# Expert blocks: the first layer's products with tokens stationary, its sums turned afterwards

**Trace summary.** How to read it: one execution, slowest core, us unless ns; L and a number is a source line. 1 busy time by engine, 2 the same in 40 slices (tenths; PEclk the granted TensorE clock), 3 DMA queues, 4 the chain that set the end, 5 groups by cost and what they waited for, 6 DMA issues and landing times. The chain is left out here.

```text
span 1942.6 us, 38560 instructions
## 1 busy us (share of the span) xinstructions
PE 1483.2 (76%) x12848; PEld 1195.8 (62%) x12849; DVE 1220.5 (63%) x2154; ACT 1007.3 (52%) x2308; POOL 393.2 (20%) x321
## 2 busy tenths in 40 slices
PE   4788876896348688888805999999999999964455
PEld 4467744775337667777703777777777777741344
DVE  5768755785656422222246777777777777659985
ACT  3566535664147444444404666666666666635441
POOL 1434324352261000000062000000000000005664
PEclk9878876876559889999956999999999999966777
DMA  4000010000355310011025223232223322210001
GB/s 138 17 10 25 17 64 17 22 21 9 120 174 174 107 42 32 30 32 32 30 82 148 57 51 64 62 73 50 50 59 65 72 51 42 42 46 1 1 1 38
DMA packets 111473, 105.03 MB, mean 54 GB/s; under 512 B 40277, under 2 KB 99794, under 8 KB 110754
## 3 DMA queue, kind: packets, MB, share of 16 engines
q1 hardware_dynamic: 108290, 96.36, 18.8%
q0 software_dynamic: 3072, 7.34, 1.2%
HBM read 50.74 MB, written 14.68 MB: 34 GB/s over the span
## 5 line engine op out<-in xcount | busy, mean ns | idle before, releaser
L739 DVE TENSOR_TENSOR a0h_pp_lo<-a0h_p,a0h_pp_hi 125x896 f16<-125x896 f32 x96 | 160.4, 1688 | 64.8 <-ACT a0h_pp_hi L825 64.5
L1764 PE MATMUL psum<-ident,a_p 112*125 112x112 f32 x768 | 143.5, 296 | 36.7 <-DVE a_pT_lo L1920 31.6
L1867 ACT ACTIVATE a_pT_hi<-psum 125x336 f16<-125x336 f32 x256 | 115.2, 450 | 107.6 <-PE psum L1764 106.7
L1494 DVE TENSOR_TENSOR m_h_lo<-m_xn,m_h_hi 128x512 f16<-128x512 f32 x70 | 48.5, 692 | 184.3 <-ACT m_h_hi L1432 184.3
L1920 DVE TENSOR_TENSOR a_pT_lo<-psum,a_pT_hi 125x336 f16<-125x336 f32 x256 | 129.6, 506 | 49.1 <-ACT a_pT_hi L1867 47.8
L1425 ACT ACTIVATE m_xn<-psum,m_b 128x128 f32<-128x128 f32 x280 | 79.8, 368 | 150.9 <-PE psum L1360 148.1
L1859 ACT ACTIVATE a_p<-psum,a_max 112x375 f32<-112x375 f32 x256 | 145.2, 567 | 5.9 <-issue 5.6
L1676 POOL TENSOR_TENSOR a_base<-xs,a_bo 112x256 f32<-112x256 f32 x16 | 13.6, 851 | 602.9 <-DVE xs L1947 602.9
L1779 PE MATMUL psum<-a_v_hi,a_pT_lo 125*112 125x64 f16 x768 | 135.6, 217 | 0.0
L1779 PE MATMUL psum<-a_v_lo,a_pT_hi 125*112 125x64 f16 x768 | 135.0, 216 | 0.0
L1779 PE MATMUL psum<-a_v_hi,a_pT_hi 125*112 125x64 f16 x768 | 131.1, 211 | 3.7 <-DVE a_on L1929 3.5
(11 more groups left out here) (310 smaller groups left out, 4992.5 us busy)
## 6 DMA issues: line engine op xcount, KB each, us to landing
a_kd<-a_kT_hi SPq DMA_DIRECT2D x128, 187.5 KB, 4.1
m_raw<-m_w_in SPq DMA_DIRECT2D x36, 512.0 KB, 4.0
a0h_vb<-a_v SPq DMA_DIRECT2D x16, 386.7 KB
a0kv_ctx<-ctx_in SPq DMA_DIRECT2D x16, 375.0 KB, 7.4
a_ctx<-ctx_in SPq DMA_DIRECT2D x16, 375.0 KB, 4.0
m_rows<-zeros SPq DMA_DIRECT2D x1, 4480.0 KB, 18.2
m_xn<-m_rows SPq DMA_DIRECT2D x35, 128.0 KB, 2.0
m_outs<-m_out SPq DMA_DIRECT2D x35, 128.0 KB, 1.7
```

The source lines that it names most:

```text
L739: v.tensor_tensor(unit_parts(pp[u], 1, k), pf[k % 2][:, :].rearrange("p (h q) -> p h q", q=NQ), unit_parts(pp[u], 0, k), ALU.subtract).the ...
L1494: v.tensor_tensor(hh[u][1][:, fs, 0:P], br[half].rearrange("p (f t) -> p f t", t=P), hh[u][0][:, fs, 0:P], ALU.subtract).then_inc(s["b_lo" ...
L1764: last = nc.tensor.transpose(ps_pt[:, t * NQ:(t + 1) * NQ], pf[h % P_BUFS][:, t * KW:(t + 1) * KW], g.ident[0:NQ, 0:NQ])
L1867: nc.scalar.activation(pT[h % 2][0][:, :], ps_pt, ACT.Copy).then_inc(s["p_hi"], 1)
```

**Timings so far.**

| what | value |
|---|---|
| time, median of 3 runs | 1949.26 us (1947.01 to 1954.13) |
| span of the profiled execution | 1942.6 us |
| expert blocks, first to last first-layer matmul | 684.1 to 967.0 us |
| PE busy over the span | 1483.2 us (76%) |
| DVE busy over the span | 1220.5 us (63%) |
| ACT busy over the span | 1007.3 us (52%) |
| 800 to 840 us: PE, ACT, DVE busy | 35.59, 19.06, 10.29 of 40 us |
| granted TensorE clock, 720 to 960 us | 1.00 |

**Computes.**

```python
gp = jax.nn.softmax(t @ Wg + bg, axis=-1)
vals, idx = jax.lax.top_k(gp, TOP_K)                     # TOP_K = 2
vals = vals / jnp.sum(vals, axis=-1, keepdims=True)
cw = jnp.zeros((T, E), t.dtype).at[jnp.arange(T)[:, None], idx].add(vals)
h = jax.nn.relu(jnp.einsum('td,edf->tef', t, W1) + b1)   # D = 256 -> FF = 1024, E = 8
eo = jnp.einsum('tef,efd->ted', h, W2) + b2
moe = jnp.einsum('te,ted->td', cw, eo).reshape(b, s, d)
dense = jax.nn.relu(x @ D1 + d1b) @ D2 + d2b
return rp[..., 0:1] * moe + rp[..., 1:2] * dense
```

**Change tried.** In the first layer of a block the tokens are the stationary operand and the weights move, 512 wide: 12 matmuls instead of 48, with the tokens on the partitions of the result. VectorE copies each half (128 x 512) from PSUM to SBUF as fp32, TensorE turns it by four 128x128 fp32 transposes into two other banks of PSUM, and ScalarE applies bias and ReLU from there as before. The second layer of block j - 1 is cut in two halves, the first ahead of the turning of block j and the second behind it; each half reads the number of the expert anew. VectorE's subtraction for block j moves into the next turn of the loop, and ScalarE's split of the next rows moves to the head of its turn.

```diff
@@ experts, TensorE @@
                     for half in range(2):
 
-                        wait(pe, s["b_relu"], 2 * (j - 2) + half + 1)
-                        for f in range(half * HALF_F, (half + 1) * HALF_F):
-                            i = 0
-                            for x, wt in terms:
-                                for k in range(DK):
-                                    last = nc.tensor.matmul(psum[:, 2 * u + half, (f % HALF_F) * P:(f % HALF_F + 1) * P],
-                                                            w1_part(wt, e, k, f), xbT[u][x][:, k, :],
-                                                            start=i == 0, stop=i == 3 * DK - 1)
-                                    i += 1
+                        wait(pe, s["b_raw"], 2 * (j - 1) + half + 1)
+                        i = 0
+                        for x, wt in terms:
+                            for k in range(DK):
+                                last = nc.tensor.matmul(psum[:, half, :], xbT[u][x][:, k, :],
+                                                        m.w1[wt][:, e, k * FF + half * BANK:k * FF + (half + 1) * BANK],
+                                                        start=i == 0, stop=i == 3 * DK - 1)
+                                i += 1
                         last.then_inc(s["b_up"], 1)
 
-                def block_down(j, u):
+                def turn_hidden(j):
+                    for half in range(2):
+                        pe.wait_ge(s["b_raw"], 2 * j + half + 1)
+                        for f in range(HALF_F):
+                            last = nc.tensor.transpose(psum[:, B_TURN + half, f * P:(f + 1) * P],
+                                                       h_raw[half][:, f * P:(f + 1) * P], g.ident[:, :])
+                        last.then_inc(s["b_turned"], 1)
+
+                def block_down(j, u, half):
                     e = expert_of(pe, j)
-                    pe.wait_ge(s["b_lo"], 2 * j + 2)
-                    wait(pe, s["b_out"], j - 1)
-                    for k in range(FT):
+                    pe.wait_ge(s["b_lo"], 2 * j + half + 1)
+                    if half == 0:
+                        wait(pe, s["b_out"], j - 1)
+                    for k in range(half * HALF_F, (half + 1) * HALF_F):
...
                 def body(j, u):
+                    begun = not (isinstance(j, int) and j == 0)
                     block_up(j, u)
                     if not is_last(j):
                         transposes(j + 1, 1 - u)
-                    if not (isinstance(j, int) and j == 0):
-                        block_down(j - 1, 1 - u)
+                    if begun:
+                        block_down(j - 1, 1 - u, 0)
+                    turn_hidden(j)
+                    if begun:
+                        block_down(j - 1, 1 - u, 1)
@@ ScalarE @@
                 def body(j, u):
+                    if not is_last(j):
+                        rows_hi(j + 1, 1 - u)
                     e = expert_of(act, j)
                     for half in range(2):
 
-                        wait_apart(act, s["b_up"], 2 * j + half + 1, s["passed"])
+                        wait_apart(act, s["b_turned"], 2 * j + half + 1, s["passed"])
...
-                                                        psum[:, 2 * u + half, f * P:(f + 1) * P], ACT.Relu,
+                                                        psum[:, B_TURN + half, f * P:(f + 1) * P], ACT.Relu,
@@ VectorE @@
+                def hidden_lo(j, u, half):
+                    dve.wait_ge(s["b_hi"], 2 * j + half + 1)
+                    fs = slice(half * HALF_F, (half + 1) * HALF_F)
+                    v.tensor_tensor(hh[u][1][:, fs, 0:P], br[half].rearrange("p (f t) -> p f t", t=P),
+                                    hh[u][0][:, fs, 0:P], ALU.subtract).then_inc(s["b_lo"], 1)
+
                 def body(j, u):
+                    begun = not (isinstance(j, int) and j == 0)
                     for half in range(2):
-                        dve.wait_ge(s["b_hi"], 2 * j + half + 1)
-                        fs = slice(half * HALF_F, (half + 1) * HALF_F)
-                        v.tensor_tensor(hh[u][1][:, fs, 0:P], br[half].rearrange("p (f t) -> p f t", t=P),
-                                        hh[u][0][:, fs, 0:P], ALU.subtract).then_inc(s["b_lo"], 1)
+                        if begun:
+                            hidden_lo(j - 1, 1 - u, half)
+                        dve.wait_ge(s["b_up"], 2 * j + half + 1)
+                        wait(dve, s["b_turned"], 2 * (j - 1) + half + 1)
+                        v.tensor_copy(h_raw[half], psum[:, half, :]).then_inc(s["b_raw"], 1)
                     if not is_last(j):
                         rows_lo(j + 1, 1 - u)
```

More of the change, by code:

```diff
@@ L1197, in experts @@
     names = ("w_hi", "w_lo", "up", "relu", "h_hi", "h_lo", "down", "biased", "added", "scattered",
-             "b_transposed", "b_x_hi", "b_x_lo", "b_up", "b_relu", "b_hi", "b_lo", "b_down", "b_out", "combined", "measured", "passed", "b2")
+             "b_transposed", "b_x_hi", "b_x_lo", "b_up", "b_raw", "b_turned", "b_relu", "b_hi", "b_lo", "b_down", "b_out", "combined", "measured", "passed", "b2")
     s = {n: g.sem("m_" + n) for n in names}
@@ L1202, in experts @@
     UP_BANKS, RELU_BUFS = 4, 4
-    B_DOWN, B_T = 4, 6
+    B_DOWN, B_T, B_TURN = 4, 6, 2
     HALF_F = FT // 2
@@ L1217, in experts @@
         xbT = [pair(g, tmp, f"m_xbT{u}", [P, DK, P]) for u in range(2)]
+        h_raw = [m.raw[i][:, 0:HALF_F * P] for i in range(2)]
         s["fetched"] = [g.sem(f"m_fetched{i}") for i in range(4)]
@@ L1373, in block_down @@
                                                     start=k == 0 and i == 0, stop=k == FT - 1 and i == 2)
-                    last.then_inc(s["b_down"], 1)
+                    if half:
+                        last.then_inc(s["b_down"], 1)
                 def body(j, u):
+                    begun = not (isinstance(j, int) and j == 0)
                     block_up(j, u)
@@ L1386, in _ @@
                 loop(pe, body)
-                block_down(BLOCKS - 1, 0)
+                for half in range(2):
+                    block_down(BLOCKS - 1, 0, half)
             @block.scalar
@@ L1433, in body @@
                                              br[half].rearrange("p (f t) -> p f t", t=P), ACT.Copy).then_inc(s["b_hi"], 1)
-                    if not is_last(j):
-                        rows_hi(j + 1, 1 - u)
                 rows_hi(0, 0)
@@ L1503, in _ @@
                 loop(dve, body)
+                for half in range(2):
+                    hidden_lo(BLOCKS - 1, 0, half)
                 output(BLOCKS - 1, 0)
```

**After the run.** The edit cost 0.55% of the run time.

The changed kernel takes 1960.41 us (median of 20 runs, 1944.93 to 1969.75); the kernel before took 1948.56 us beside it (20 runs, 1935.14 to 1960.56). The ratio is 1.0055, with a 95% interval of 1.0035 to 1.0074: slower, by about 11 us. The profiled execution has a span of 1954.9 us, 12.3 us longer than that of before.

What follows compares the result with a forecast made beforehand. TensorE's own sequence was taken to bound the 35 expert blocks: 1.4 us saved, less 1.0 for transposes and 0.25 for the read, nets 0.15 a block, 5 us in all, less 1 us in the last: 1945 us, between 1930 and 1958.

Steps and rivals of the forecast that it cites:

- slower by over 0.5%: Whole kernel: the outcome of a time more than 0.5% longer than before, given a chance of 0.21.
- the first of the prediction: Expert blocks: TensorE sets the pace, busy 35.6 of 40 us, so its own sequence is what counts.
- The prediction's case for the other side: Expert blocks: added read costs its full 0.57 to 0.87 us, a block grows by 0.3 us, kernel 1960 us.
- the added read of the expert number: Expert blocks, third read, behind eight queued transposes: charged 0.25 us a block, as the queue can fill.
- The narrow first layer: First layer of a block: 48 narrow matmuls, 4.01 us, give way to 12 wide ones, 2.6 us, removing 1.4 us.
- The eight transposes: Expert blocks, turning the hidden layer: eight fp32 transposes at 0.12 to 0.13 us each add 1.0 us.
- VectorE's copies: Expert blocks: two 128x512 copies, near 0.7 us each, fall into idle time, covered by the second layer's first half.
- The net of 5 us: All 35 expert blocks: 0.15 us gained a block, 5 us in all; the last block gives back 1 us.
- The prediction's opposite case: Expert blocks: added read hidden and old reads shortened by a full queue, gaining 0.5 us a block, kernel 1932 us.

**Why the prediction was wrong.**

The forecast was a gain of about 5 us and a time of 1945 us, between 1930 and 1958, with slower by over 0.5% the least likely of the three cases. The kernel came out at 1960.41 us, at a ratio of 1.0055 to the one before.

The main cause of the measured loss lies outside the stage that the prediction summed up. The profile shows that instructions are loaded in pieces of 16 KB, blocks of 256 instructions, and a place is an instruction's number modulo 256. The change shortened TensorE's program by 382 instructions ahead of the second attention, and so moved the attention's loop from place 44 to place 174 in the blocks of 256 instructions. There the 1631 instructions of the loop cover eight blocks and not seven, they are fetched again in each turn (95 instruction packets and not 51), the branch back to the loop's head takes 4.1 to 4.6 us and not 0.2, and TensorE's multiplier stops five times for up to 2.9 us (13.7 us in all). The second attention took 659.0 us and not 639.2. The kernel before, with nothing done to it but its loop moved to the same place, became slower by a ratio of 1.0092 (1.0072 to 1.0112), about 18 us. The changed kernel with its loop moved back was level with the kernel before (1.0000, 0.9976 to 1.0023), and moved by a whole block of 256 it was slow again (1.0108). The step that failed is the first of the prediction, that what counts is TensorE's own sequence in the expert blocks: nothing was allowed for a stage whose code is not touched, and nothing, inside the blocks, for the arrival of the rows. The late rows are the reason why no gain stood against the moved loop: with the rows loaded one block earlier, and nothing else, the changed kernel's expert blocks took 234.1 us and not 286.4.

The prediction's case for the other side named 1960 us, which is what was measured, but by luck: it had every block grow by 0.3 us through the added read of the expert number, and the blocks did not grow (286.4 against 288.9 us in all), and the added read cost nothing.

The steps inside the expert blocks, one by one:

- The narrow first layer costs 4.01 us a block and the wide one 2.6 us. Right: ten of the twelve wide matmuls start between 823.35 and 825.51 us, so that the twelve take 2.6 us.
- The eight transposes cost 1.0 us by the pace of those in the attention. Right, a little less: from 820.49 to the next matmul at 821.36 it is 0.87 us.
- VectorE's copies fall into idle time. Right: in the changed kernel TensorE waits for them once in the whole run, for 0.4 us.
- The change adds a third read of the expert number to each block, ahead of the second half of the second layer, at a cost of 0.25 us. Wrong: it costs nothing, as that second half starts in step behind the transposes. That a full queue hides a read was right; the charge of 0.25 us was too high.
- The net of 5 us. The size came out near (288.9 against 286.4 us, 2.5 us less), but by luck, for two large errors nearly cancel. By the terms as measured the block should have lost 4.01 - 2.6 - 0.87 = 0.54 us, 19 us in all, and the old reads came under the matmuls as well once the rows were early. A step was missing: when are the rows of the next block there? They are asked for only behind the store of the block before (824.24 us) and land some 2 us later. The old first layer of 4.0 us covered that; the new one of 2.6 us does not. TensorE waited 14.4 us in 26 blocks for it.
- That wait is dearer than it looks. The read of the expert number stands behind it in program order, so that it could not run under the matmuls and showed as 0.46 us of idle time ahead of the second layer (11.9 us in 26 blocks). With that read put ahead of the wait, and nothing else, the expert blocks took 265.4 us and not 286.4. With the rows loaded one block earlier they took 234.1 us, and the kernel 1903.77 us, at a ratio of 0.9790 to the one before, in spite of the refetching. The same early load in the kernel before brought nothing (1944.96 against 1947.79 us).

The sums of the case, then: the new form of the first layer is worth about 55 us in the expert blocks (288.9 against 234.1 us), the late rows took 52 of them, the moved loop took another 11 to 21 (by the ratios of the changed kernel as it is and moved by a whole block against moved back), and the end is 11 us slower. The prediction's opposite case, 0.5 us a block from a full queue, named the mechanism of this gain but put it at a third of what it is: 54.8 / 35 = 1.6 us a block.

On the place of the loop, the Trainium skill's page "Runtime: NRT & Kernel Launch" says in the section "Instruction fetch mechanics" that TensorE's instruction memory holds 2048 instructions in blocks of 256. The same section says that a taken branch to a target outside the current window of two pages forces a fetch before execution goes on. With the loop on eight blocks the traces agree: the branch back takes 4.1 to 4.6 us. On seven blocks they do not: the target lies 1631 instructions back, far beyond two pages of 256, and the branch takes 0.2 us, with no instruction packet between 1260 and 1640 us. There the measurement decides. An estimate from the page's 2048 instructions is that a loop stays when it fits them together with the block behind it; that this block counts is an inference from 7 and 8 blocks, and no run here tried another length or another place.

Open: what moves the clock in the second attention. The changed kernel has 0.83 in the 20 us around its first stop, but the kernel before with its loop moved has 1.00 around a stop of 2.4 us, and the changed kernel with its loop moved back has 0.88 from 1240 to 1260 us without a stop, and 646.7 us in the attention against 639.2. Open too is how the 31 us between the run with the read ahead and the run with early rows divide between TensorE's idle time for the rows (15.8 us in 25 blocks, 0.63 us each, so 22 us in 35) and the gaps and pipeline tails beside it.

**What to carry to other kernels.**

When a stage is made shorter, list the transfers that it used to cover, with the time at which each is issued and lands, and look at what stands behind their waits in program order: a register read behind a wait cannot start before the wait is over, and here cost 0.6 us a block on top of it. When a change adds or removes instructions, look at every later loop of the same engine: its length and its place in blocks of 256 can decide whether it is fetched once or in each turn. The packets on the instruction queue and the duration of the branch back show it in one line each. A stage that became slower with its code unchanged is a reason to look there first, and an experiment that only moves the code settles it.

**What the runs showed of the hardware.**

- TensorE's loop of 1631 instructions is kept over five turns when it covers 7 blocks of 256 instructions, and fetched again in each turn (about 9 packets of 16 KB) when it covers 8; the price was 11 to 21 us in a kernel of 1950 us.
- The branch back to the loop's head takes 0.2 us on TensorE's sequencer when the loop is kept and 4.0 to 4.7 us, over all runs with that place of the loop, when it is fetched again; up to 3.0 us of that are idle time of the multiplier.
- Narrow matmuls (128 columns) whose operand's address comes from a register start 84 ns apart, and the sequencer has no lead over the array: the read of a table entry behind them starts at 811.6 us, when the transposes ahead of it have begun (811.58), and leaves 0.57 us of idle time, even when the rows are early. Behind matmuls 512 wide, 0.22 us apart, the read starts 1.5 us ahead of the transposes (805.0 and 806.57) and leaves no idle time. Behind eight fp32 transposes, 0.11 us apart, it leaves none either.
